# Expert rows gathered as early and late, a fifth gather left out, and the expert groups written out

## The edit

Low and high become early and late. Early is a token's row from experts 0 and 1 (its first, if it is one of these), gathered as soon as both have written; late is its row from expert 2, or its second one of experts 0 and 1. VectorE weighs and adds both. The loop over the two groups is written out on TensorE, ScalarE and VectorE, and the fifth gather with its turns, copies and splits is left out. The split of the tenth step's w2 weights goes ahead of the step's gating on ScalarE and VectorE; in the last group that of the ninth step goes ahead of the hidden tile's copy on ScalarE.

```diff
 # GpSimd
-                for e in range(NE + 1):
+                for e in range(NE):
...
-                pool.wait_ge(scratch_written, 16 * T + 16 * ST * (NE - 1))
-                for n, (dst, landed) in enumerate(((low, low_in), (high, high_in))):
+                for n, (dst, landed) in enumerate(((early, early_in), (late, late_in))):
+                    pool.wait_ge(scratch_written, 16 * T + 16 * ST * (NE - 2 + n))
                     for t in range(T):
-                        gather(dst[t], y_dram[0:(NE - 1) * CAP, :], row_i[n][:, t:t + 1], landed[t])
-                for t in range(T):
-                    pool.wait_ge(low_weighed, t + 1)
-                    pool.tensor_tensor(x[:, t, :], x[:, t, :], low[t], ALU.add).then_inc(low_added, 1)
+                        gather(dst[t], y_dram[0:(NE - 2 + n) * CAP, :], row_i[n][:, t:t + 1], landed[t])
 # TensorE
-                with pe.Fori(0, NE // 2) as g:
+                for g in range(NE // 2):
...
-                        if i < FULL - 1:
+                        if i < FULL - 1 and 2 * g + h < NE - 1:
...
 # ScalarE
-                with act.Fori(0, NE // 2) as g:
+                for g in range(NE // 2):
...
+                        else:
+                            w2_hi(g, j, b)
                         act.wait_ge(f_used, l_w1(g, j) + 1)
...
-                        if j == PT - 2:
-                            with act.If(g > NE // 2 - 2):
-                                weigh_low(0)
-                        if not nxt:
-                            w2_hi(g, j, b)
...
+                        sooner = last_g and j == PT - 2
                         if nxt:
                             act.wait_ge(f_used, l_before(g, 2, j))
+                        if sooner:
+                            w2_hi(g, j, b)
                         act.wait_ge(hid_ready, PT * g + (j + 3))
...
-                        if nxt:
+                        if nxt and not sooner:
                             w2_hi(g, j, b)
-                        if j == PT - 2:
-                            with act.If(g > NE // 2 - 2):
-                                weigh_low(1)
-                                weigh_low(2)
 # VectorE
-                with dve.Fori(0, NE // 2) as g:
+                early_at = {4: 0, 6: 1, 7: 2}
+                for g in range(NE // 2):
...
+                        if not nxt:
+                            w2_lo(g, j, b)
...
+                        if last_g and j == PT - 2:
+                            late_result(0)
                         dve.wait_ge(f_used, l_w3(g, j) + 1)
...
-                        dve.wait_ge(f_hi, l_w2(g, j) + 1)
-                        dve.scalar_tensor_tensor(out=w2b[b][1], in0=raw[w2_slot[b]][:], scalar=W_SCALE, in1=w2b[b][0],
-                                                 op0=ALU.mult, op1=ALU.subtract).then_inc(f_lo, 1)
+                        if nxt:
+                            w2_lo(g, j, b)
+                        if last_g and j in early_at:
+                            early_result(early_at[j])
...
-                        if j == PT - 1:
-                            with dve.If(g > NE // 2 - 2):
-                                high_result(0)
+                        if last_g and j == PT - 1:
+                            late_result(1)
+                            late_result(2)
...
                 last_lo(0)
                 last_lo(1)
-                high_result(1)
                 last_lo(2)
                 last_lo(3)
-                last_result(0)
-                last_result(1)
-                high_result(2)
-                for n in range(2, 2 * T):
+                for n in range(2 * T):
                     last_result(n)
```

More of the change, by code:

```diff
@@ L195, in gnn_moe_kernel @@
         xg = [[a[:, 0:KD * CAP].rearrange("p (k c) -> p k c", k=KD) for a in pair] for pair in xg_flat]
-        low = [xt[0][:].rearrange("p k n -> p (k n)").bitcast(F32)[:, 0:D],
+        early = [xt[0][:].rearrange("p k n -> p (k n)").bitcast(F32)[:, 0:D],
                xt[1][:].rearrange("p k n -> p (k n)").bitcast(F32)[:, 0:D], same[:]]
-        high = [xrows[1][:, 0, :], xrows[1][:, 1, :], staged[:, 0, :]]
+        late = [xrows[1][:, 0, :], xrows[1][:, 1, :], staged[:, 0, :]]
         neg16 = negmask[:].rearrange("p t n -> p (t n)").bitcast(F16)
@@ L307, in gnn_moe_kernel @@
         expert_done = sem("expert_done")
[L308 to L311, removed]
+        early_in = [sem(f"early_in{t}") for t in range(T)]
+        early_added = sem("early_added")
+        late_added = sem("late_added")
         last_hi = sem("last_hi")
@@ L314, in gnn_moe_kernel @@
         last_spread = sem("last_spread")
-        high_in = [sem(f"high_in{t}") for t in range(T)]
+        late_in = [sem(f"late_in{t}") for t in range(T)]
         block = ctx.enter_context(nc.Block())
@@ L728, in sparse @@
                     for st, rows_ in enumerate(SR):
-                        c = NE * st + e % NE
+                        c = NE * st + e
                         gather(xrows[e % 2][0:rows_, st, :], xn_dram[:], tok[0:rows_, c:c + 1], rows_in[e % 2])
                 pool.wait_ge(rows_made, 1)
-                pool.wait_ge(scratch_written, 16 * T + 16 * ST * (NE - 1))
-                for n, (dst, landed) in enumerate(((low, low_in), (high, high_in))):
+                for n, (dst, landed) in enumerate(((early, early_in), (late, late_in))):
+                    pool.wait_ge(scratch_written, 16 * T + 16 * ST * (NE - 2 + n))
                     for t in range(T):
-                        gather(dst[t], y_dram[0:(NE - 1) * CAP, :], row_i[n][:, t:t + 1], landed[t])
-                for t in range(T):
-                    pool.wait_ge(low_weighed, t + 1)
-                    pool.tensor_tensor(x[:, t, :], x[:, t, :], low[t], ALU.add).then_inc(low_added, 1)
+                        gather(dst[t], y_dram[0:(NE - 2 + n) * CAP, :], row_i[n][:, t:t + 1], landed[t])
             choose(pool, nc.gpsimd.engine, lambda: None, sparse)
@@ L1199, in sparse @@
                     if n == 0:
-                        pe.wait_ge(xg_split, 4 * (NE + 1))
+                        pe.wait_ge(xg_split, 4 * NE)
                     if n == 2:
@@ L1497, in w2_hi @@
                     act.activation(w2b[b][0], raw[w2_slot[b]][:], ACT.Copy, scale=W_SCALE).then_inc(f_hi, 1)
-                def weigh_low(t):
-                    act.wait_ge(low_in[t], 16)
-                    act.activation(low[t], low[t], ACT.Copy, scale=wgt[0][:, t:t + 1]).then_inc(low_weighed, 1)
-                with act.Fori(0, NE // 2) as g:
+                for g in range(NE // 2):
                     for j in range(PT):
@@ L1506, in sparse @@
                         b, nxt = j % 2, j < PT - 1
+                        last_g = g == NE // 2 - 1
                         if nxt:
                             f_part(w1_slot[1 - b], landed(g, j + 1, 0), 0, (f_used, l_w1(g, j) + 1))
+                        else:
+                            w2_hi(g, j, b)
                         act.wait_ge(f_used, l_w1(g, j) + 1)
@@ L1512, in sparse @@
                                        ).then_inc(sig_ready, 1)
-                        if j == PT - 2:
-                            with act.If(g > NE // 2 - 2):
-                                weigh_low(0)
-                        if not nxt:
-                            w2_hi(g, j, b)
                         if nxt:
                             f_part(w1_slot[1 - b] + 1, landed(g, j + 1, 1), 1, (f_used, l_w3(g, j) + 1))
+                        sooner = last_g and j == PT - 2
                         if nxt:
                             act.wait_ge(f_used, l_before(g, 2, j))
+                        if sooner:
+                            w2_hi(g, j, b)
                         act.wait_ge(hid_ready, PT * g + (j + 3))
                         act.activation(ht[b][0][:, 0:CAP], hid[b][:, 0:CAP], ACT.Copy).then_inc(hid_hi, 1)
-                        if nxt:
+                        if nxt and not sooner:
                             w2_hi(g, j, b)
-                        if j == PT - 2:
-                            with act.If(g > NE // 2 - 2):
-                                weigh_low(1)
-                                weigh_low(2)
                         if j == FULL:
                             results(g, 0)
-                        if i < FULL - 1:
+                        if i < FULL - 1 and 2 * g + h < NE - 1:
                             rows_hi(1 - h, 8 * g + (4 * h + 4 + i), i, bank[6:8])
-                    with act.If(g < NE // 2 - 1):
+                    if not last_g:
                         f_part(w1_slot[0], landed(g, PT, 0), 0, (f_used, l_w1(g, PT - 1) + 1))
@@ L1537, in sparse @@
                         results(g, 1)
-                act.wait_ge(xg_split, 4 * (NE + 1))
+                act.wait_ge(xg_split, 4 * NE)
                 for n in range(2 * ST):
@@ L1929, in picks @@
                     dve.memset(pick[n][:, :, NE - 1], 0.0)
```

(43 more changed lines are left out.)

## The computation

```python
weights = softmax(where(expert >= E - N_RESERVED, -inf, xf @ gate_w.T))   # E = 8, N_RESERVED = 4
top_w, top_idx = top_k(weights, 2); top_w = top_w / sum(top_w)
cw = zeros((T, E)).at[arange(T)[:, None], top_idx].add(top_w)
h = silu(einsum('td,edh->teh', xf, w1)) * einsum('td,edh->teh', xf, w3)   # d = 1024, h = 704
y = einsum('teh,ehd->ted', h, w2)
out = x + einsum('te,ted->td', cw, y)
```

## Baseline

| | before |
|---|---|
| median of 3 runs | 515.8 us (514.07 to 519.25) |
| the profiled execution: its own time | 514.31 us |
| its span, and mean granted TensorE clock | 512.6 us, 0.993 |
| busy: TensorE, VectorE, ScalarE, GpSimd | 486.4, 364.9, 279.9, 117.8 us |
| chain that ended last: TensorE, VectorE, issue, ScalarE, DMA | 61%, 17%, 11%, 8%, 2% |
| DMA over the span, mean | 210 GB/s |

### One profiled run, no edit

How to read it: one execution, slowest core, us unless ns; L and a number is a source line. 1 busy time by engine, 2 the same in 40 slices (tenths; PEclk the granted TensorE clock), 3 DMA queues, 4 the chain that set the end, 5 groups by cost and what they waited for, 6 DMA issues and landing times.

```text
span 512.6 us, 12448 instructions
## 1 busy us (share of the span) xinstructions
PE 486.4 (95%) x4696; PEld 374.6 (73%) x4696; DVE 364.9 (71%) x812; ACT 279.9 (55%) x491; POOL 117.8 (23%) x147
## 2 busy tenths in 40 slices
PE   6998999999999999999988999989999999999986
PEld 6865666666777777677778998648888868887852
DVE  6599885444677777777768287988766776766777
ACT  3654444445677677777777014244555554555641
POOL 6037677720111101001060000500010010000650
PEclk9999999999999999999999999989999999999998
DMA  7779999999998878778869934297898599877923
GB/s 286 264 176 226 204 194 231 211 250 226 279 247 198 175 179 186 173 179 195 197 162 183 194 120 126 78 284 218 224 264 260 166 299 314 240 203 241 314 98 123
DMA packets 161203, 107.47 MB, mean 210 GB/s; under 512 B 104677, under 2 KB 145925, under 8 KB 161161
## 3 DMA queue, kind: packets, MB, share of 16 engines
q1 hardware_dynamic: 154400, 91.76, 71.1%
q0 software_dynamic: 5280, 11.70, 7.3%
q10 hardware_dynamic: 1480, 3.44, 2.0%
HBM read 75.14 MB, written 7.10 MB: 160 GB/s over the span
## 4 chain that ended last, share of the span: by engine, by line
PE 61%; DVE 17%; issue 11%; ACT 8%; DMA 2%; ACTq 1%; DVEq 1%
PE bank L776 22%; PE bank L1148 13%; PE bank L1162 7%; PE bank L975 6%; DVE xn L1609 3%; PE bank L918 2%; PE bank L900 2%; ACT xn L1269 2%; DMA w<-xn 1%; DVE pt L1589 1%; PE bank L750 1%; PE bank L806 1%; ACT w L1413 1%; DVE same L1668 1%; ACT y L1356 1%
## 5 line engine op out<-in xcount | busy, mean ns | idle before, releaser
L776 PE MATMUL bank<-xt_hi,w 128*128 128x384 f16 (+1 forms) x416 | 96.8, 314 | 1.5 <-DMA w<-xn 1.5
L1148 PE MATMUL bank<-xn,w 128*128 128x224 f16 x800 | 95.3, 259 | 1.4 <-DVE kt_hi L2057 1.2
L1148 PEld LDWEIGHTS bank<-xn,w 128*128 128x128 f16 x800 | 76.7, 98 | 3.2 <-DVE kt_hi L2057 2.1
L1836 DVE SCALAR_TENSOR_TENSOR w<-raw,w 128x1024 f16<-128x1024 f32 x45 | 56.0, 1249 | 17.0 <-ACT w L1413 16.7
L776 PE MATMUL bank<-xt_lo,w 128*128 128x384 f16 (+1 forms) x208 | 64.1, 314 | 0.0
L1413 ACT ACTIVATE w<-raw 128x1024 f16<-128x1024 f32 x45 | 47.1, 1053 | 27.7 <-PE bank L1148 25.8
L1609 DVE SCALAR_TENSOR_TENSOR xn<-raw,xn 128x1024 f16<-128x1024 f32 x44 | 53.8, 1223 | 10.7 <-ACT xn L1269 10.1
L776 PEld LDWEIGHTS bank<-xt_hi,w 128*128 128x128 f16 x416 | 39.7, 98 | 24.4 <-DMA w<-xn 1.7
L675 POOL DMA_INDIRECT edge_mask<-val,place x48 | 50.7, 1055 | 21.2 <-issue 14.6
L1269 ACT ACTIVATE xn<-raw 128x1024 f16<-128x1024 f32 x44 | 46.5, 1056 | 1.3 <-DMA w<-xn 0.7
L1333 ACT ACTIVATE probs<-masked,negmax 128x384 f32<-128x384 f32 x48 | 29.5, 615 | 22.3 <-DVE negmax L1740 20.7
(11 more groups left out here) (270 smaller groups left out, 1021.5 us busy)
## 6 DMA issues: line engine op xcount, KB each, us to landing
raw<-in_L_ffn_w SPq DMA_DIRECT2D x62, 512.0 KB, 4.8
raw<-in_L_gnn_wq SPq DMA_DIRECT2D x8, 512.0 KB, 5.2
raw<-in_L_gnn_wk SPq DMA_DIRECT2D x8, 512.0 KB, 4.6
raw<-in_L_gnn_wv SPq DMA_DIRECT2D x8, 512.0 KB, 4.6
raw<-in_L_gnn_wiq SPq DMA_DIRECT2D x8, 512.0 KB, 4.7
raw<-in_L_gnn_wik SPq DMA_DIRECT2D x8, 512.0 KB, 4.6
raw<-in_L_gnn_wiv SPq DMA_DIRECT2D x8, 512.0 KB, 4.1
raw<-in_L_gnn_wo SPq DMA_DIRECT2D x8, 512.0 KB, 4.5
```

Source lines behind the costliest of these rows:

```text
L776: mm = pe.matmul(acc, w[wi][:, k, :], act[ai][:, k, :], start=(k == 0 and wi == 0 and ai == 0), stop=(k == KD - 1 and wi == 1))
L1148: mm = pe.matmul(bank[which][:, 0:CAP], w[wi][:, k, :], xe[ai][:, k, :], start=(k == 0 and wi == 0 and ai == 0), stop=(k == KD - 1 and wi ...
L1836: dve.scalar_tensor_tensor(out=wb[b][1][:].rearrange("p k c -> p (k c)"), in0=raw[slot][:], scalar=W_SCALE, in1=wb[b][0][:].rearrange("p k ...
```

## Timing with the edit

The edit saved 1.3% of the run time.

| | before | after |
|---|---|---|
| median, 4 runs each | 516.81 us (514.07 to 519.25) | 510.13 us (508.0 to 512.55) |
| ratio after to before | | 0.9867, 95% interval 0.9819 to 0.9915 |
| the profiled execution: its own time | 514.31 us | 512.55 us |
| its span, and mean granted clock | 512.6 us, 0.993 | 510.8 us, 0.995 |
| busy: TensorE, VectorE, ScalarE, GpSimd | 486.4, 364.9, 279.9, 117.8 us | 484.8, 363.7, 274.8, 108.2 us |

A forecast was written before the change was run, and what follows sets the result against it. TensorE was taken to set the pace, other engines mattering only where it waits, at the end. Gains of 1.6 + 2.4 + 1.9 + 0.7 less 0.4 make 6.2 us, so 509.7 us, range 507.3 to 512.6.

The forecast's parts named there:

- four turns that go are worth 1.6 us: Expert stage: leaving out four turns of the unused fifth gather, 0.39 us each, takes 1.6 us off TensorE.
- The last weight half is late: Last down projection: ScalarE's first half comes behind fifth-gather work and weighing; moving the split and removing work saves 2.4 us.
- With the wait the slow down projection goes, 1.9 us: Last down projection, right behind the wait: 4.45 us returns to the 2.59 of the same twelve matmuls, saving 1.9 us.
- The add of the third row tile leaves the last results, 0.7 us: Kernel's end: VectorE's 1.27 us add moves out from among the last results, saving an estimated 0.7 us.
- A new wait of 0.4 us at full clock: Last expert: TensorE may wait some 0.4 us for the first halves of its rows, a loss.
- The early adds fit into VectorE's idle time: VectorE: three early adds, 3.8 us, fall into idle time; four row splits that go repay most of it.
- Written out, the groups cost nothing: Loop over the two groups: writing it out should cost nothing, as the first pass, also new code, kept TensorE busy.
- the feared starving for instructions: Written-out second group: fetched while DMA engines are near full, TensorE or VectorE starves; losing 10 us gives 520; slower 0.04.

## Review

### Why the prediction was right in its sum, and where it was wrong

Predicted were 509.7 us (507.3 to 512.6) and a gain of 6.2 us. Measured were 510.13 us against 516.81 (timed a second time, 511.12 against 516.33) and, in the traces, 6.17 us from the second expert step to the end, a stretch of 160.41 us before and of 154.24 and 154.25 after. The main cause of the gain is that GpSimd no longer adds rows while VectorE splits the weights and hidden tiles of the last steps. With those adds alone left out of the kernel before, the wait of 2.4 us ahead of the last down projection was gone, the kernel took 512.13 us against 516.07 (ratio 0.9927, 0.9896 to 0.9958), and the stretch shrank by 3.1 of the 6.2 us: 2.4 for the wait and 1.3 for the clock behind it, less 0.7 lost behind the spread. That the sum fits so closely is in part luck, as the first and third step below show.

- **TensorE sets the pace; four turns that go are worth 1.6 us.** The number came out, not all of its reason. The ninth step's down projection starts 1.59 us earlier, but the four steps without their turns give 1.27 of it: in one of them a longer wait for VectorE (0.52 for 0.21 us) takes most of the turn back. The other 0.32 us lie ahead of the turns, where the prediction had put nothing. Nor do the turns pay alone: with the fifth gather left out and the groups written out, and the adds kept, the stretch was only 0.5 us shorter (159.9), because VectorE's held instructions grew with it and the wait went from 2.37 to 3.14 us.
- **The last weight half is late because ScalarE makes its first half only behind the fifth gather's work and the weighings.** This step failed as the cause of the wait. Without GpSimd's adds ScalarE still made the first half behind both works, and TensorE lost only 0.13 us there; the first half itself came 1.24 us earlier, since nothing held VectorE ahead of it. The wait came from two VectorE instructions that GpSimd's adds held, 2.47 us for 1.23 and 1.69 us for 0.39. Through the first, the split of the last hidden tile started 1.11 us later; the second adds 1.30; together 2.41 us, which is what the gap between the last two down projections lost with the adds gone. The cross-check: with the split put early and GpSimd's second and third add later, all three kept, the wait was gone there and came back as 0.70 and 1.69 us ahead of the two halves of the spread; the ratio was 0.9999 (0.9965 to 1.0034). So another order can remove this wait, but of the runs only those with GpSimd's adds away made a clear gain in the stretch; the split early with the adds where they were was not tried. The size, 2.4 us, was right because the change takes the adds away too. The early place of the split has its own use there: put behind the two late adds in the changed kernel, it cost 2.4 us.
- **With the wait the slow down projection goes, 1.9 us.** Right in these two traces: from its start to the spread's, the last down projection took 4.29 us before and 2.97 after, the wait of 0.22 us included, and the granted clock there was 0.63 and 0.51 in two windows of 2 us before, near the level of 1.2 GHz, and 1.00 after. That a wait brings it is not so firm: the clock fell behind idle times of 2.37 and 3.14 us, but with the split put behind the late adds in the changed kernel TensorE waited 2.27 us and the clock stayed at 1.00; that kernel lost 2.4 us, the wait alone. Nor did the fall come in every execution of the kernel before: of 31 timed beside the experiments one had a mean granted clock of 1.000 and one of 0.999, where the traced one, with this fall and one some 160 us earlier, had 0.993. How often this term is there to be gained stays open, and what decides it as well.
- **The add of the third row tile leaves the last results, 0.7 us.** Right: from the spread's start to the end 9.43 us became 8.71. In the kernel without GpSimd's adds, where two high adds still stand among the last expert's splits and results, it was 10.09 us and VectorE was busy throughout: this part of the gain needs the late adds ahead of the last rows.
- **A new wait of 0.4 us at full clock.** It came at half the size: 0.22 us of idle time ahead of the spread, and 0.21 in the kernel without GpSimd's adds, where the clock was 1.00 there too.
- **The early adds fit into VectorE's idle time.** Right: no wait of TensorE on them shows in the last group. With the weighing and the adds moved to VectorE, nothing else changed and without the early gathers, the stretch was 158.04 us of the 160.41, and the kernel took 514.57 us (ratio 0.997, 0.9936 to 1.0003, so not told from no change); the third of them came too late there, and TensorE waited 0.91 us ahead of the spread. In the changed kernel, which gathers the first group's rows as soon as they are written, all three adds are done by the eighth step, where VectorE has idle time.
- **Written out, the groups cost nothing.** Right: between the two groups, from the first group's last two down projections to the next one, 15.39 us became 15.24, and the feared starving for instructions showed nowhere.

VectorE's hold by GpSimd follows what the page "SBUF — State Buffer" of the Trainium skill says in "Who interferes with whom": a VectorE instruction with two inputs in SBUF contends with a GpSimd instruction that reads SBUF, the port pair that they share is an exclusive lock, and the order of issue decides who blocks. The traces agree: beside GpSimd's second and third add before, VectorE instructions that read PSUM kept their 0.62, 0.38 and 0.39 us, and those with both inputs in SBUF that started during an add ended 0.26 to 1.1 us behind its end. By that rule each overlap could have been priced, as an estimate, at up to an add's 2.35 us.

### What to carry to other kernels

Compare each instruction near the end with its like elsewhere in the same trace: here two that took twice and four times their usual time were held by another engine, and the releaser shown for TensorE's wait was VectorE's last split, the victim and not the cause. Work taken off a busy engine and given to GpSimd is not free if it reads SBUF beside VectorE's two-input operations; the same adds in VectorE's own idle time left a shorter stretch (158.04 us for 160.41), though the whole kernel's time could not be told from before. A saving ahead of a wait is worth little until the wait itself goes: here four turns of 0.39 us, left out alone, gave 0.5 us.

### What the runs showed of the hardware

- The hold is nearly whole, not a sharing. A weight split of 1.23 us took 2.47, 2.46 and 3.21 us in three traces (the kernel before, the one with the split early and two adds later, and the one without the fifth gather). It had started 0.97, 0.96 and 0.24 us behind GpSimd's add, and ended 1.08 to 1.10 us behind the add's end each time. The reverse shows as well: with the split early and the adds later, an add of GpSimd that started while VectorE added rows took 2.71 us and not 2.35:

```profile
497.69 1.28 DVE L2039 SCALAR_TENSOR_TENSOR x<-keyb,wgt,x 128x1024 f32<-128x1024 f32 x1
...
498.46 2.71 POOL L740 TENSOR_TENSOR x<-x,xt_lo 128x1024 f32<-128x1024 f32 x1 [8.24 <-ACT xt_lo L1501]
```

- An instruction with one input in PSUM passed beside the same adds. From before, while GpSimd added from 492.77 to 495.13 us:

```profile
494.20 0.62 DVE L2003 TENSOR_TENSOR xn<-bank,xn 128x448 f16<-128x448 f32 x1 [1.28 <-ACT xn L1466]
494.74 0.38 DVE L2057 SCALAR_TENSOR_TENSOR kt_hi<-bank,kt_hi 128x224 f32<-128x224 f32 x1
```

- TensorE's granted clock fell to 0.50 behind idle times of 2.37 us (the kernel before) and 3.14 us (without the fifth gather) and not behind one of 2.27 us (the changed kernel with the split behind the late adds), with the engine busy almost without a break for some 20 us ahead of each. One trace stands for each, and the mean clocks of the other executions differ, so this is no threshold.
